# Wide experts: another way to the sigmoid, copies on another engine, a longer weight ring and contiguous weight loads

## What was changed

- The sigmoid is exp(-ln(1 + exp(-gate))), with the logarithm (a new float32 tile, two buffers) and the second exponential on ScalarE; VectorE's reciprocal is gone.
- The copies of the turned x rows and of y go from ScalarE to VectorE.
- The inner rows are turned one step later (i - 3), and the down product too: the last argument of `Mixture`, the lag, goes from 3 to 4.
- The weight ring holds 8 experts. Gate and up are loaded as one contiguous run a partition each, and TensorE reads both halves with a stride. GpSimd now waits until one expert's weights have landed before it issues the next expert's; the kernel before issued the next expert's first and waited then.
- `y_ready` becomes two semaphores.
- ScalarE's function tables are loaded by hand at five places.

```diff
@@ -13,6 +13,9 @@
 I32 = mybir.dt.int32
 U32 = mybir.dt.uint32
 ds = bass.ds
+
+SINE_SET, TANH_SET, ROOT_SET = "trig_and_small", "exp_and_others", "sqrt_and_others"
+POWER_SET, SIGMOID_SET = "natural_log_exp_and_others", "sigmoid_and_others"
 P = 128
 NB, S, H = 4, 512, 512
...
@@ -96,8 +99,10 @@
 def norm_scales_scalar(act, nc, k, var_ready, sqrt_ready):
+    nc.scalar.preload_act_table_set(ROOT_SET)
     act.wait_ge(var_ready, 1)
     nc.scalar.activation(k.deviation[:, :], k.veps[:, :], ACT.Sqrt).then_inc(sqrt_ready, 1)
+    nc.scalar.preload_act_table_set(POWER_SET)
 def set_up(nc, k):
...
@@ -152,6 +157,7 @@
+            nc.scalar.preload_act_table_set(TANH_SET)
...
@@ -780,7 +786,7 @@
         N = mix.blocks
         W = 2 * I0
         U = 4
-        RING = 4
+        RING = 8
         GU, DN = HC * W, 2 * H
         xs = [sb(f"xs{n}", [P, H], BF16) for n in range(U)]
         ys = [sb(f"ys{n}", [P, H], BF16) for n in range(U)]
...
@@ -790,6 +796,7 @@
         gu = [sb(f"gu{n}", [P, W], BF16) for n in range(2)]
         power = [sb(f"power{n}", [P, I0], BF16) for n in range(2)]
         below = [sb(f"below{n}", [P, I0], BF16) for n in range(2)]
+        log = [sb(f"log{n}", [P, I0], F32) for n in range(2)]
         sigmoid = [sb(f"sigmoid{n}", [P, I0], BF16) for n in range(2)]
         silu = [sb(f"silu{n}", [P, I0], BF16) for n in range(2)]
         inner = [sb(f"inner{n}", [P, I0], BF16) for n in range(2)]
...
@@ -803,17 +810,19 @@
         w_ready = sem("w_ready")
         xT_made, xT_kept = sem("xT_made"), sem("xT_kept")
         gu_made, gu_kept, power_ready = sem("gu_made"), sem("gu_kept"), sem("power_ready")
-        below_ready, sigmoid_ready, silu_ready = sem("below_ready"), sem("sigmoid_ready"), sem("silu_ready")
+        below_ready, log_ready = sem("below_ready"), sem("log_ready")
+        sigmoid_ready, silu_ready = sem("sigmoid_ready"), sem("silu_ready")
         inner_ready = sem("inner_ready")
         innerT_made, innerT_kept = sem("innerT_made"), sem("innerT_kept")
-        y_made, y_ready = sem("y_made"), sem("y_ready")
+        y_made = sem("y_made")
+        y_ready = [sem(f"y_ready{n}") for n in range(2)]
         y_stored = [sem(f"y_stored{n}") for n in range(U)]
         held = sem("held")
         LAG = mix.lag
         LATE = 5
-        gate_in = k.L0_gate.rearrange("e (p c) n -> e p c n", c=HC)
-        up_in = k.L0_up.rearrange("e (p c) n -> e p c n", c=HC)
+        gate_in = k.L0_gate.rearrange("e (p c) n -> e p (c n)", c=HC)
+        up_in = k.L0_up.rearrange("e (p c) n -> e p (c n)", c=HC)
         down_in = k.L0_down.rearrange("e (p c) n -> e p (c n)", c=2)
         block = stack.enter_context(nc.Block())
...
@@ -824,40 +833,40 @@
                 at = sp.value_load(mix.rows_at[0:1, ds(i, 1)], min_val=0, max_val=mix.blank)
                 sp.dma_start(xs[n][:, :], mix.sorted[ds(at, P), :]).then_inc(x_loaded[n], 16)
-            def save(i, n):
-                sp.wait_ge(y_ready, i + 1)
+            def save(i, turn, n):
+                sp.wait_ge(y_ready[n % 2], turn * (U // 2) + n // 2 + 1)
                 sp.dma_start(mix.results[ds(i * P, P), :], ys[n][:, :]).then_inc(y_stored[n], 16)
             def step(i, turn, n):
                 load(i + U, n)
                 if not isinstance(i, int) or i >= LATE:
-                    save(i - LATE, (n - LATE) % U)
+                    save(i - LATE, turn + (n - LATE) // U, (n - LATE) % U)
             for n in range(U):
                 load(n, n)
             lead(step, 2 * U, U)
             steps(sp, 2 * U, N - U, U, step)
             for i in range(N - U - LATE, N):
-                save(i, i % U)
+                save(i, i // U, i % U)
             for n in range(U):
                 sp.wait_ge(y_stored[n], N // U * 16)
         @block.gpsimd
         def _(pool):
             def load(e, turn, n):
-
-                if not isinstance(e, int) or e >= RING:
-
-                    done = pool.value_load(mix.ends[0:1, ds(e - RING, 1)], min_val=1, max_val=N)
-                    hold(pool, y_made, done, held)
-                w = wgu[:, n * GU:(n + 1) * GU].rearrange("p (c n) -> p c n", n=W)
-                pool.dma_start(w[:, :, 0:I0], gate_in[ds(e, 1)].rearrange("a p c n -> (a p) c n")).then_inc(w_loaded[n], 16)
-                pool.dma_start(w[:, :, I0:W], up_in[ds(e, 1)].rearrange("a p c n -> (a p) c n")).then_inc(w_loaded[n], 16)
-                pool.dma_start(wd[:, n * DN:(n + 1) * DN], down_in[ds(e, 1)].rearrange("a p n -> (a p) n")).then_inc(w_loaded[n], 16)
                 if not isinstance(e, int) or e >= 1:
                     before = turn if n > 0 else turn - 1
                     pool.wait_ge(w_loaded[(n - 1) % RING], (before + 1) * 48)
                     pool.sem_inc(w_ready, 1)
+
+                if not isinstance(e, int) or e >= RING:
+
+                    done = pool.value_load(mix.ends[0:1, ds(e - RING, 1)], min_val=1, max_val=N)
+                    hold(pool, y_made, done, held)
+                half = GU // 2
+                pool.dma_start(wgu[:, n * GU:n * GU + half], gate_in[ds(e, 1)].rearrange("a p n -> (a p) n")).then_inc(w_loaded[n], 16)
+                pool.dma_start(wgu[:, n * GU + half:(n + 1) * GU], up_in[ds(e, 1)].rearrange("a p n -> (a p) n")).then_inc(w_loaded[n], 16)
+                pool.dma_start(wd[:, n * DN:(n + 1) * DN], down_in[ds(e, 1)].rearrange("a p n -> (a p) n")).then_inc(w_loaded[n], 16)
             lead(load, RING, RING)
             steps(pool, RING, E0, RING, load)
...
@@ -878,9 +887,10 @@
                 pe.wait_ge(xT_kept, i + 1)
                 need(pe, gu_kept, i - 1)
                 slot = owner % RING
+                w = wgu[:, ds(slot * GU, GU)].rearrange("p (t c n) -> p t c n", t=2, n=I0)
                 for c in range(HC):
                     mm = nc.tensor.matmul(bank_gu[n % 2][:, 0:W], xT[n % 2][:, c * P:(c + 1) * P],
-                                          wgu[:, ds(slot * GU + c * W, W)], start=(c == 0), stop=(c == HC - 1))
+                                          w[:, :, c, :], start=(c == 0), stop=(c == HC - 1))
                 mm.then_inc(gu_made, 1)
             def turn_inner(i, n):
...
@@ -890,10 +900,10 @@
                     mm = nc.tensor.transpose(bank_t[n % 2][:, c * P:(c + 1) * P], inner[n % 2][:, c:I0:2], k.ident_b[:, :])
                 mm.then_inc(innerT_made, 1)
-            def down(i, n, owner):
+            def down(i, turn, n, owner):
                 slot = owner % RING
                 pe.wait_ge(innerT_kept, i + 1)
-                need(pe, y_ready, i - 1)
+                need(pe, y_ready[n % 2], turn * (U // 2) + n // 2)
                 for c in range(2):
                     mm = nc.tensor.matmul(bank_y[n % 2][:, :], innerT[n % 2][:, c * P:(c + 1) * P],
                                           wd[:, ds(slot * DN + c * H, H)], start=(c == 0), stop=(c == 1))
...
@@ -904,12 +914,12 @@
                 if inside or i < N:
                     owners = pe.value_load(mix.owners[0:1, ds(i, 1)], min_val=0, max_val=E0 * PAIR - 1)
                     gate_up(i, n, owners % PAIR)
-                if inside or 2 <= i < N + 2:
-                    turn_inner(i - 2, n - 2)
+                if inside or 3 <= i < N + 3:
+                    turn_inner(i - 3, n - 3)
                 if inside or LAG <= i < N:
-                    down(i - LAG, n - LAG, owners // PAIR)
+                    down(i - LAG, turn + (n - LAG) // U, (n - LAG) % U, owners // PAIR)
                 elif i >= N:
-                    down(i - LAG, n - LAG, pe.value_load(mix.owner[0:1, i - LAG:i - LAG + 1], min_val=0, max_val=E0 - 1))
+                    down(i - LAG, turn + (n - LAG) // U, (n - LAG) % U, pe.value_load(mix.owner[0:1, i - LAG:i - LAG + 1], min_val=0, max_val=E0 - 1))
                 if inside or i + 2 < N:
                     turn_rows(i + 2, turn + (n + 2) // U, n + 2)
...
@@ -922,59 +932,58 @@
         @block.scalar
         def _(act):
-            def make_power(i, n):
+            def keep_gate_up(i, n):
                 act.wait_ge(gu_made, i + 1)
                 need(act, inner_ready, i - 1)
                 nc.scalar.activation(gu[n % 2][:, :], bank_gu[n % 2][:, 0:W], ACT.Copy).then_inc(gu_kept, 1)
+
+            def make_power(i, n):
                 act.wait_ge(gu_kept, i + 1)
+                need(act, below_ready, i - 1)
                 nc.scalar.activation(power[n % 2][:, :], gu[n % 2][:, 0:I0], ACT.Exp, scale=-1.0).then_inc(power_ready, 1)
-            def keep_rows(i, n):
-                act.wait_ge(xT_made, i + 1)
-                need(act, gu_made, i - 1)
-                nc.scalar.activation(xT[n % 2][:, :], bank_x[n % 2][:, 0:H], ACT.Copy).then_inc(xT_kept, 1)
+            def make_log(i, n):
+                act.wait_ge(below_ready, i + 1)
+                need(act, sigmoid_ready, i - 1)
+                nc.scalar.activation(log[n % 2][:, :], below[n % 2][:, :], ACT.Ln).then_inc(log_ready, 1)
+
```

(79 more changed lines are left out.)

## What the kernel has to compute

```python
def _L0_ffn_ref(hidden_states, gate_w, gate_proj, up_proj, down_proj):
    ...
    sorted_inputs = jnp.take(x2d, token_idx, axis=0).astype(jnp.bfloat16)
    group_sizes = jnp.bincount(flat_sel, length=NUM_EXPERTS)
    gate_k = gate_proj.astype(jnp.bfloat16)
    up_k = up_proj.astype(jnp.bfloat16)
    down_k = down_proj.astype(jnp.bfloat16)
    layer_w0 = jax.lax.ragged_dot(sorted_inputs, gate_k, group_sizes, preferred_element_type=jnp.bfloat16)
    layer_w1 = jax.lax.ragged_dot(sorted_inputs, up_k, group_sizes, preferred_element_type=jnp.bfloat16)
    intermediate = jax.nn.silu(layer_w0) * layer_w1
    expert_out = jax.lax.ragged_dot(intermediate, down_k, group_sizes, preferred_element_type=jnp.bfloat16)
    ...
x = x + jnp.tanh(g_xattn[0]) * _L0_xattn_ref(...)
x = x + jnp.tanh(g_ffn[0]) * _L0_ffn_ref(_layernorm(x, axis=-1), ...)
x = x + jnp.tanh(g_xattn[1]) * _L1_xattn_ref(...)
x = x + jnp.tanh(g_ffn[1]) * _L1_ffn_ref(...)
```

## Where the time went without the edit

| what | value |
|---|---|
| median time | 2693.23 us |
| the profiled execution's span | 2692.3 us |
| PE, DVE, ACT, POOL busy, whole kernel | 1767.5, 1521.4, 911.8, 607.9 us |
| wide experts, 500 to 1027 us: PE, DVE, ACT busy | 331.79, 368.13, 401.47 us |
| the same stretch: granted clock, DMA share | 0.99, 0.89 |
| reciprocal of the sigmoid, 128x192, x192 | 258.5 us, 1346 ns each |
| queue of the weights (q0), 520 to 1000 us | 59.1% of 16 engines' time |
| last issue of gate and up weights | 917.8 us |
| granted clock, DMA share in 600 to 900 us | 1.00, 1.02 |
| granted clock, DMA share in 930 to 1010 us | 1.00, 0.31 |

### One profiled run, no edit

The page is one execution under the profiler, slowest core; times in us unless marked ns, Lnnn a source line. Parts: engine busy times, 40 slices in busy tenths (PEclk is TensorE's granted clock), DMA queues, the critical chain, the costliest instruction groups (busy, mean ns, idle before and its releaser), DMA issues. The chain is left out here.

```text
span 2692.3 us, 40326 instructions
## 1 busy us (share of the span) xinstructions
PE 1767.5 (66%) x8066; PEld 932.0 (35%) x8067; DVE 1521.4 (57%) x3105; ACT 911.8 (34%) x1676; POOL 607.9 (23%) x802
## 2 busy tenths in 40 slices
PE   3885054366666664424728899998686089999990
PEld 1444022244444443422302333333236044444440
DVE  3449743367677774665546887888555223333334
ACT  2221022377777784311204555555301001111110
POOL 0001577432222205771000111111101500000005
PEclk9885577699999997666857999999895599999995
DMA  3000465699999837991154566555320552241106
GB/s 98 0 4 0 150 228 199 135 190 186 183 184 175 165 101 278 413 411 51 47 97 73 87 88 87 81 78 83 53 67 4 222 227 99 96 172 47 47 24 191
DMA packets 279209, 344.51 MB, mean 128 GB/s; under 512 B 98268, under 2 KB 218652, under 8 KB 274972
## 3 DMA queue, kind: packets, MB, share of 16 engines
q1 hardware_dynamic: 173628, 214.99, 30.0%
q0 software_dynamic: 100352, 123.77, 20.0%
q10 hardware_dynamic: 5184, 5.25, 0.6%
HBM read 251.30 MB, written 126.22 MB: 140 GB/s over the span
## 5 line engine op out<-in xcount | busy, mean ns | idle before, releaser
L1690 DVE TENSOR_REDUCE xa_top<-xa_bank_u 128x1 f32<-128x512 f32 x568 | 367.8, 688 | 120.9 <-PE xa_bank_u L1547 118.1
L1666 ACT ACTIVATE xa_p<-xa_bank_s 128x1024 f32<-128x1024 f32 x264 | 257.4, 1022 | 219.3 <-PE xa_bank_s L1567 219.3
L2002 PE MATMUL ex_bank_h<-ex_w,ex_xT 128*128 x640 | 286.9, 601 | 9.1 <-POOLq L1979 4.8
L882 PE MATMUL ex_bank_gu<-ex_wgu,ex_xT 128*128 x768 | 159.9, 331 | 186.7 <-ACT ex_xT L935 162.3
L1547 PE MATMUL xa_bank_u<-xa_ks,xa_qs 96*128 96x512 bf16 x568 | 216.7, 407 | 71.9 <-DMA xa_ks<-xa_of_head_wide 44.0
L977 DVE RECIPROCAL ex_sigmoid<-ex_below 128x192 bf16<-128x192 bf16 x192 | 258.5, 1346 | 0.1
L2077 DVE TENSOR_TENSOR ex_glu<-ex_bank_h,ex_bias 128x512 f32<-128x512 f32 x40 | 27.7, 692 | 274.4 <-PE ex_bank_h L2002 274.4
L1536 POOL DMA_DIRECT2D attendedT<-xa_attended x128 | 62.3, 486 | 516.1 <-DVE xa_attended L1726 506.2
L2002 PEld LDWEIGHTS ex_bank_h<-ex_w,ex_xT 128*128 128x128 f32 x640 | 118.9, 191 | 153.3 <-issue 153.3
L1567 PE MATMUL xa_bank_s<-xa_qs,xa_ks 120*128 120x512 bf16 x528 | 159.2, 389 | 2.4 <-ACT xa_p L1666 2.4
L882 PEld LDWEIGHTS ex_bank_gu<-ex_wgu,ex_xT 128*128 128x128 bf16 x768 | 73.9, 96 | 238.4 <-issue 216.8
(11 more groups left out here) (268 smaller groups left out, 3047.1 us busy)
## 6 DMA issues: line engine op xcount, KB each, us to landing
ex_xs<-mix_sorted SPq DMA_DIRECT2D x192, 128.0 KB, 3.3
mix_results<-ex_ys SPq DMA_DIRECT2D x192, 128.0 KB, 3.8
tw_raw<-in_L_ffn_w_dram SPq DMA_DIRECT2D x10, 2048.0 KB, 24.6
w1T<-tw_w1T SPq DMA_DIRECT2D x8, 2048.0 KB, 15.5
ex_w<-w1T POOLq DMA_DIRECT2D x8, 2048.0 KB, 9.3
xa_qs<-query_parts SPq DMA_DIRECT2D x108, 128.0 KB, 5.2
xa_ks<-key_parts SPq DMA_DIRECT2D x108, 128.0 KB, 8.3
ex_wgu<-in_L_ffn_gate_proj_dram POOLq DMA_DIRECT2D x64, 192.0 KB, 4.5
```

Source lines behind the costliest of these rows:

```text
L882: mm = nc.tensor.matmul(bank_gu[n % 2][:, 0:W], xT[n % 2][:, c * P:(c + 1) * P], wgu[:, ds(slot * GU + c * W, W)], start=(c == 0), stop=(c ...
L1666: nc.scalar.activation(p[half * QUAD + j][:, n * 2 * S:(n + 1) * 2 * S], bank_s[n][:, :], ACT.Exp).then_inc(exp_ready, 1)
L1690: nc.vector.tensor_reduce(top[:, j * HG + h:j * HG + h + 1], bank_u[u % 2][:, :], AX_X, ALU.max).then_inc(unit_used, 1)
L2002: mm = nc.tensor.matmul(bank_h[n % 2][:, half * I1:(half + 1) * I1], xT[n % 2][:, c * P:(c + 1) * P], w1[:, ds(slot * UP + c * W + half * ...
```

## On the chip

Change in run time: +2.0%.

The changed kernel took 2747.76 us (median of 4 runs, 2743.27 to 2756.18) against 2694.05 us before: the ratio is 1.0201, with a 95% interval of 1.0173 to 1.0228, 54 us slower. The forecast was 2683 us.

A forecast was written before the change was run, and what follows sets the result against it. TensorE's own stream was taken to set the wide experts' pace; 11 us from lighter weight traffic and perhaps 2 from table loads, less under 3 for lag, net 10 us: 2683 us, range 2655 to 2710.

The forecast's parts named there:

- lighter weight traffic: Wide experts' stage: quarter as many gate and up pieces shorten TensorE's owner reads, gaining 11 us.
- table loads: ScalarE's function tables loaded ahead of its waits: may gain 2 us.
- one more block of lag: Wide experts' stage: running one block further behind costs under 3 us.
- The strongest way to slower: Wide experts: longer ScalarE and VectorE chain delays gate-and-up copies, 2.88 us a block, 0.14 us more; kernel ends at 2720 us.
- The overlap of neighbouring instructions: On the wide experts' ScalarE and VectorE chain: should keep it near 2.3 us, under TensorE's pace.
- The 0.2 us for hand-overs: Wide experts' ScalarE and VectorE chain: added to 2.68 us end to end, giving 2.88 us a block.
- ScalarE and VectorE weren't the limit: Wide experts' stage: dropping the 1.346 us reciprocal and moving copies to VectorE is worth nothing by itself.
- two thirds of the gap between loaded and unloaded stretches: Wide experts: share of the 17 us from removing weight traffic that fewer gate and up pieces should give, 11 us.

## Afterwards

### Why the prediction was wrong

**The main cause wasn't in the sum.** The prediction summed lighter weight traffic, table loads and one more block of lag to 10 us gained. The step that failed is that it put at nothing, without a reason, the moved wait: GpSimd now waits until one expert's weights have landed before it issues the next expert's. That put issue and landing of each expert end to end, 7.61 us an expert where there had been 6.63. With the loads overlapped TensorE frees a slot of the ring each 6.34 us; in the changed kernel 95.8 us of its idle time ended only when weights had landed. With that wait alone put back behind the issue, the changed kernel took 2682.76 us instead of 2747.76; with that wait alone moved in the old kernel, it took 2806.17 us instead of about 2692. The rows for it were in the trace before: issues of 0.75 and 0.74 us ahead of the third, which landed 6.2 us behind its own issue, make 7.7 us from the first issue to the last landing, more than the 6.63 us an expert that the loads then took. The ring of 8 instead of 4 couldn't help, as the loads of two experts were never in flight together. To issue an expert's loads before the wait for those of the expert before was worth 65 us in the changed kernel and 114 us in the old one.

**The clock followed the wait.** While TensorE waited for weights, its granted clock was 0.87 in 600 to 900 us, and four products took 1.28 us behind a wait of 3.66 us instead of 0.82. With the loads overlapped it was 1.00 again. The wide experts' stage took 568.0 us with the loads in series and 500.8 us with them overlapped; of the 67.2 us between, TensorE was busy for 38.9 us and idle for 28.3 us. So more of the stage's loss is slower products than idle time, and most of the 95.8 us took the place of other idle time.

**The strongest way to slower was the wrong one.** It was the chain of logarithm, exponential and products on ScalarE and VectorE, with 2.68 to 2.88 us a block. In the changed kernel with overlapped loads, that chain held ScalarE up once in 181 copies, by 0.8 us, and a block took 2.63 us (99 owner's reads in 260 us). One price in it was too high: the x copy was taken at ScalarE's 0.582 us and took VectorE 0.419 us, so that the same chain by the rows after is 0.490 + 0.356 + 0.353 + 0.351 + 0.258 + 0.419 + 0.248 = 2.48 us. The overlap of neighbouring instructions that the prediction counted on shows in the changed kernel: where the chain held ScalarE up, one gate-and-up copy started at 711.94 us and the next at 714.06 us, 2.12 us apart. On ScalarE the copy, the logarithm and the exponential took 0.49, 0.35 and 0.35 us, and the next instruction started 0.38, 0.26 and 0.25 us behind the start of each. The 0.2 us for hand-overs was the author's estimate; the two between ScalarE and VectorE took 0.03 and 0.09 us there.

**That ScalarE and VectorE weren't the limit** held as far as it goes: after the change both idled more, and the kernel was slower. That freeing them is worth nothing was not shown: with the loads overlapped the changed kernel's stage is 12.4 us shorter than that of the old kernel with the hand-placed table loads alone (500.8 against 513.2 us), and contiguous weights, added to the latter alone, gave 1.7 us of it. Which of the other changes gave the rest stays open.

**Lighter weight traffic: the size was off.** The prediction took 11 us for quartering the pieces of gate and up, through a shorter read of the block's owner. Contiguous loads of gate and up, added to the old kernel with the table loads, gave 1.5 us (2681.21 to 2679.74 us), inside the spread, and the read was 384 ns, where it had been 422 in the kernel before, not near 303. The step that failed in this term is taking two thirds of the gap between loaded and unloaded stretches: fewer pieces of the same bytes left the queue at 57.3% of the DMA engines' time, from 70.3%. The third term, under 3 us lost by one more block of lag, was not measured alone.

**Table loads: mis-sized.** The prediction took 2 us for them, an estimate with no row behind it; the old kernel with them alone took 2681.21 us instead of 2691.78, 10.6 us less. In the first attention a load of 1.28 us stood in each of four turns between TensorE's product and its copy, where TensorE waits, and the granted clock rose from 0.89 to 0.94 over 40 to 180 us.

**A cost outside the changed stage.** Nothing in the prediction looked at the second attention, whose code is the same. It took 507.9 us instead of 498.6, since the change put 95 more instructions into VectorE's program ahead of its loop, and VectorE then stalled for 2.3 to 2.6 us at each of three jumps back. With 33 idle instructions more ahead of the loop, the changed kernel with overlapped loads went from 2682.76 to 2663.97 us, and 95 idle instructions in the old kernel with table loads brought the stalls, 2681.21 to 2702.25 us.

So by these runs the 54 us are: the serial loads, +65; the place of VectorE's loop, +9 in the profile; the table loads, -11; the rest of the new stage, -12. That makes 51. With the 19 to 21 us that moving the loop was worth in the two pairs of kernels it makes 61 to 63, so the account closes to within 10 us and not closer.

### What to carry to other kernels

Read a moved wait in a diff as you would a new instruction: ask how many loads are in flight between issue and wait, and hold issue plus landing of one item against the pace of its user. A deeper ring bought nothing here, since its filler waits for each load before the next. When a change adds instructions ahead of a long loop with few turns, compare the stages behind it as well: here stalls of 2.3 to 2.6 us at each of three jumps back came with an attention that took 9.3 to 20.8 us more. Idle instructions ahead of the loop moved this both ways: 33 took the stalls away in one kernel (19 us less), and 95 brought them about in another (21 us more).

### What the runs showed of the hardware

VectorE stalled for 2.3 to 2.6 us, with nothing to wait for that the profile shows, behind each jump back of the attention's loop, and in that stage the instruction queue moved 20 packets instead of 4. Adding 33 instructions ahead of the loop took the stalls away, adding 95 to a kernel without them brought them. In all eight kernels the stalls and the 20 packets come together or not at all. Which places of the loop bring them, beyond the three that were run, and what passes between a jump and the stall, was not shown.

In both shifted pairs the attention changed by more than the stalls of VectorE themselves, 15.9 and 20.8 us against 7.2 and 7.6 us. The granted clock moved with them: from 0.96 to 0.98 where the stalls went, and from 0.99 to 0.95 where they came.

TensorE's read of a block's owner from SBUF took 302 ns (median) in the changed kernel with overlapped loads, with the weights' queue at 59.2% of the DMA engines, and 384 ns in the old kernel with table loads and contiguous weights, at 57.3%. What sets it stays open.
